# One output half of eight samples per PSUM bank: main matmuls of 512 columns, and three masks per round

## The edit

A bank now holds one output half of eight samples. A unit is six matmuls of 512 columns instead of twelve of 256, but a group's `x` must be there as a whole, in both feature halves and in both split parts, before either of its units can start; the early waits by unit become waits by group, and unit 0's columns are split as well, since unit 1 uses them. The first load is 256 KB instead of two of 128 KB. The four column tiles of `ranks` now hold pairs of two groups, and each output half needs all four pairs in row tiles of its own, so `mask_z` writes `z` three times: once straight (128 partitions), and twice over 64 partitions with the halves exchanged. The last unit is still worked in two halves, now of samples.

```diff
-BANK = C * UN
+BANK = GB * F
...
-        z = [sb(f"z{s}", [P, 2 * PAIR], F32) for s in range(2)]
+        z = [sb(f"z{s}", [P, PAIRS * PAIR], F32) for s in range(2)]
...
-            for g, piece in ((0, "x00"), (0, "x01"), (0, "x1"), (1, "x0")):
+            for g, piece in ((0, "x0"), (0, "x1"), (1, "x0")):
                 load_piece(g, piece)
...
             for c in range(C):
                 split_w(c)
-            for u in (1, 2):
-                split_x_unit(u)
+                split_x_unit(c)
+            split_x_unit(2)
...
-                nc.vector.tensor_tensor(z[k % 2][:, :], pz[:, 0:2 * PAIR],
+                nc.vector.tensor_tensor(z[k % 2][:, 0:2 * PAIR], pz[:, 0:2 * PAIR],
                                         mask[:, :, :, :].rearrange("p g b f -> p (g b f)"),
                                         ALU.mult).then_inc(z_ready, 1)
+                for half in range(2):
+                    near, far = slice(half * 64, (half + 1) * 64), slice((1 - half) * 64, (2 - half) * 64)
+                    nc.vector.tensor_tensor(z[k % 2][near, 2 * PAIR:], pz[far, 0:2 * PAIR],
+                                            mask[far, :, :, :].rearrange("p g b f -> p (g b f)"),
+                                            ALU.mult).then_inc(z_ready, 1)
...
-            def main_pass(u, n, c, o):
+            def main_pass(u, n, c):
                 w, x = PASSES[n]
-                unit, lo, _ = unit_of(u)
-                at = unit % 2 * BANK + c * UN
-                return nc.tensor.matmul(py[u % BANKS][:, o * UN:(o + 1) * UN], w[:, c, o * P:(o + 1) * P],
-                                        x[unit // 2 % XR][:, at:at + UN],
-                                        start=u < LATE_BIAS and (n, c, o) == (0, 0, 0), stop=False,
-                                        skip_group_check=True)
+                unit, lo, hi = unit_of(u)
+                g, o = unit // C, unit % C
+                return nc.tensor.matmul(y_of(u), w[:, c, o * P:(o + 1) * P],
+                                        x[g % XR][:, c * BANK + lo:c * BANK + hi],
+                                        start=u < LATE_BIAS and (n, c) == (0, 0), stop=False, skip_group_check=True)
...
             def wait_x(g):
-                pe.wait_ge(x_lo_ready, 2 * g + 1)
+                pe.wait_ge(x_lo_ready, 2 * (g + 1))
...
-                    for o in range(C):
-                        nc.tensor.matmul(py[0][:, o * UN:(o + 1) * UN], w_raw[:, c, o * P:(o + 1) * P],
-                                         x_unit(0, c * UN, (c + 1) * UN), start=(c, o) == (0, 0), stop=False,
-                                         skip_group_check=True)
+                    pe.wait_ge(landed[0][f"x{c}"], 16)
+                    nc.tensor.matmul(y_of(0), w_raw[:, c, 0:P], x_unit(c), start=c == 0, stop=False,
+                                     skip_group_check=True)
...
-                pe.wait_ge(z_ready, k + 1)
-                for n in range(2):
-                    for o in range(C):
-                        for tile in range(TILES):
-                            u = TILES * k + tile
...
+                pe.wait_ge(z_ready, 3 * (k + 1))
+                for layer in range(PAIRS):
+                    for tile in range(TILES):
+                        g, o = 2 * k + tile % 2, tile // 2
+                        pair = (layer + 2 * o) % PAIRS
+                        u = C * g + o
...
             first_unit()
-            early_unit(1).then_inc(main_done, 1)
-            early_unit(2)
-            early_unit(3).then_inc(main_done, 1)
+            wait_x(0)
+            pe.wait_ge(w_lo_ready, C)
+            unit(1).then_inc(main_done, 1)
+            main(1)
             ranks(0)
-            early_unit(4)
+            wait_x(2)
+            unit(4)
             ranks(1)
```

More of the change, by code:

```diff
@@ L16 @@
 G = B // GB
-UB = 4
-UN = UB * F
-BANK = C * UN
+BANK = GB * F
 PAIR = 2 * F
+PAIRS = GB // 2
 TILES = 4
@@ L24 @@
 IN_LEN = X_LEN + V_LEN + U_LEN
-PIECES = {"x00": (0, UN), "x01": (UN, UN), "x0": (0, BANK), "x1": (BANK, BANK), "v": (X_LEN, V_LEN),
-          "u": (X_LEN + V_LEN, U_LEN)}
+PIECES = {"x0": (0, BANK), "x1": (BANK, BANK), "v": (X_LEN, V_LEN), "u": (X_LEN + V_LEN, U_LEN)}
 EARLY = 4
@@ L43, in unit_of @@
         return u, 0, BANK
-    return UNITS - 2, (u - UNITS + 2) * UN, (u - UNITS + 3) * UN
+    return UNITS - 2, (u - UNITS + 2) * BANK // 2, (u - UNITS + 3) * BANK // 2
 def low_rank_layer(nc, packed, wT, bias_in, out):
@@ L63, in low_rank_layer @@
         x_lo = [sb(f"x_lo{s}", [P, X_LEN], F32R) for s in range(XR)]
-        z = [sb(f"z{s}", [P, 2 * PAIR], F32) for s in range(2)]
+        z = [sb(f"z{s}", [P, PAIRS * PAIR], F32) for s in range(2)]
         cond_fc = sb("cond_fc", [P, C * B + C], F32)
-        bias = sb("bias", [P, 2 * G, C, UB], F32)
+        bias = sb("bias", [P, G, C, GB], F32)
         blocks = sb("blocks", [P, GB], F32)
@@ L107, in x_unit, with v_of, u_of @@
             return raw[u // 2][:, u % 2 * BANK + lo:u % 2 * BANK + hi]
[L109 to L118, removed]
+        def v_of(g, c, pair):
+            at = X_LEN + (c * PAIRS + pair) * PR
+            return raw[g][:, at:at + PR]
+        def u_of(k, tile, layer):
+            at = X_LEN + V_LEN + layer % 2 * P
+            return raw[2 * k + layer // 2][PR * tile:PR * (tile + 1), at:at + P]
         def f32(ap):
@@ L128, in bias_of @@
             unit, lo, hi = unit_of(u)
-            return (bias[:, unit, lo // UN:hi // UN, :].rearrange("p c b -> p (c b)")
+            return (bias[:, unit // C, unit % C, lo // F:hi // F]
                     .unsqueeze(2).to_broadcast([P, (hi - lo) // F, F]))
@@ L260, in split_x_unit @@
                 cols = slice(u % 2 * BANK, (u % 2 + 1) * BANK)
-                dve.wait_ge(x_hi_ready, u)
+                dve.wait_ge(x_hi_ready, u + 1)
                 nc.vector.tensor_tensor(x_lo[u // 2 % XR][:, cols], x_unit(u), f32(x_hi[u // 2 % XR][:, cols]),
@@ L265, in split_x @@
             def split_x(g):
-                dve.wait_ge(x_hi_ready, 2 * g + 1)
+                dve.wait_ge(x_hi_ready, 2 * (g + 1))
                 nc.vector.tensor_tensor(x_lo[g % XR][:, :], x_of(g), f32(x_hi[g % XR][:, :]),
@@ L299, in _ @@
                 split_w(c)
-            for u in (1, 2):
-                split_x_unit(u)
+                split_x_unit(c)
+            split_x_unit(2)
             dve.wait_ge(bias_landed, 16)
             nc.vector.tensor_tensor(
-                bias[:, :, :, :], cond_fc[:, 0:C * B].rearrange("p (u c b) -> p u c b", c=C, b=UB),
-                cond_fc[:, C * B:].unsqueeze(1).unsqueeze(3).to_broadcast([P, 2 * G, C, UB]),
+                bias[:, :, :, :], cond_fc[:, 0:C * B].rearrange("p (g c b) -> p g c b", c=C, b=GB),
+                cond_fc[:, C * B:].unsqueeze(1).unsqueeze(3).to_broadcast([P, G, C, GB]),
                 ALU.add).then_inc(bias_ready, 1)
@@ L351, in first_unit @@
                     pe.wait_ge(w_landed[c], 16)
-                    pe.wait_ge(landed[0][f"x0{c}"], 16)
-                    for o in range(C):
-                        nc.tensor.matmul(py[0][:, o * UN:(o + 1) * UN], w_raw[:, c, o * P:(o + 1) * P],
-                                         x_unit(0, c * UN, (c + 1) * UN), start=(c, o) == (0, 0), stop=False,
-                                         skip_group_check=True)
+                    pe.wait_ge(landed[0][f"x{c}"], 16)
+                    nc.tensor.matmul(y_of(0), w_raw[:, c, 0:P], x_unit(c), start=c == 0, stop=False,
+                                     skip_group_check=True)
             def unit(u):
                 wait_seed(u)
-                _, lo, hi = unit_of(u)
                 for c in range(C):
                     for n in range(len(PASSES)):
-                        for o in range(lo // UN, hi // UN):
-                            last = main_pass(u, n, c, o)
-                return last
[L367 to L371, removed]
+                        last = main_pass(u, n, c)
+                return last
             def main(g):
@@ L380, in ranks @@
                 for g in (2 * k, 2 * k + 1):
-                    for piece in early_x(g) + ("v",) if g < EARLY else ("all",):
+                    for piece in (("x0", "x1", "v") if g < EARLY else ("all",)):
                         pe.wait_ge(landed[g][piece], 16)
                 if k >= 1:
-                    pe.wait_ge(z_ready, k)
-                for n in range(2):
+                    pe.wait_ge(z_ready, 3 * k)
+                for layer in range(2):
                     for c in range(C):
                         for tile in range(TILES):
[L388 to L391, removed]
+                            g, pair = 2 * k + tile % 2, tile // 2 * 2 + layer
+                            at = c * BANK + pair * PAIR
+                            last = nc.tensor.matmul(pz[PR * tile:PR * (tile + 1), layer * PAIR:(layer + 1) * PAIR],
+                                                    v_of(g, c, pair), x_of(g)[:, at:at + PAIR],
```

(43 more changed lines are left out.)

## What the kernel has to compute

```python
def layer(x, u, v, b, W, fc_bias):          # B = 128 samples, F = 64, IN = OUT = 256, R = 16
    z1 = einsum('bfi,bir->bfr', x, v[:, 0]) / 256
    z = einsum('bfr,bor->bfo', z1, u[:, 0]) / 16
    y = einsum('bfi,oi->bfo', x, W) + fc_bias + z + b
    return gelu(y, approximate=False)
x = x + layer(x, side, side, cond[:, None, :], W, fc_bias)
```

## Where the time went without the edit

| | us |
|---|---|
| median of three runs (lowest to highest) | 76.62 (76.43 to 77.15) |
| the profiled execution | 76.53 |
| its span, first to last instruction | 74.8 |
| TensorE matmuls busy | 69.7 (93%) |
| weight loads busy | 63.2 (84%) |
| ScalarE busy | 50.5 (67%) |
| VectorE busy | 45.8 (61%) |
| main matmuls, 3 x 124 of 128x256 | 26.5 + 25.3 + 25.3, means 292, 283 and 283 ns |
| one mask, 128x256, x8 | 0.423 |
| chain that ended last | TensorE 69%, sync queue 11%, DMA 10%, ScalarE 3%, VectorE 2% |

### Its profile

The page is one execution under the profiler, slowest core; times in us unless marked ns, Lnnn a source line. Parts: engine busy times, 40 slices in busy tenths (PEclk is TensorE's granted clock), DMA queues, the critical chain, the costliest instruction groups (busy, mean ns, idle before and its releaser), DMA issues.

```text
span 74.8 us, 2111 instructions
## 1 busy us (share of the span) xinstructions
PE 69.7 (93%) x899; PEld 63.2 (84%) x899; DVE 45.8 (61%) x70; ACT 50.5 (67%) x87; POOL 0.7 (1%) x7
## 2 busy tenths in 40 slices
PE   3999999999899999999999999999999999999900
PEld 1377998989788999899989998999989998999900
DVE  3146363827996669464973498267936496474840
ACT  0755699109897899189945997389908993685510
POOL 3000000000000000000000000000000000000000
PEclk9999999999999999999999999999999999999999
DMA  0899999899999999999999897817060516027494
GB/s 3 286 309 354 360 389 291 319 404 413 414 418 424 373 425 408 431 406 422 324 383 364 325 280 257 365 71 287 11 278 9 241 39 280 0 120 287 188 385 149
DMA packets 7209, 21.50 MB, mean 287 GB/s; under 512 B 800, under 2 KB 2720, under 8 KB 7200
## 3 DMA queue, kind: packets, MB, share of 16 engines
q1 hardware_dynamic: 6912, 21.11, 74.8%
q10 hardware_dynamic: 288, 0.26, 1.0%
HBM read 12.98 MB, written 8.39 MB: 286 GB/s over the span
## 4 chain that ended last, share of the span: by engine, by line
PE 69%; SPq 11%; DMA 10%; ACT 3%; DVE 2%; issue 1%; ACTq 0%
PE py L337 50%; PE py L407 10%; SPq L141 10%; DMA raw<-packed 10%; PE pz L389 8%; DVE raw L286 2%; ACT x_hi L203 1%; ACT py L218 1%; ACT py L211 1%; SPq L149 1%; ACTq L202 0%
## 5 line engine op out<-in xcount | busy, mean ns | idle before, releaser
L286 DVE TENSOR_TENSOR raw<-py,raw 128x512 f32<-128x512 f32 (+1 forms) x33 | 20.8, 668 | 9.8 <-ACT py L218 9.7
L337 PE MATMUL py<-x_hi,w_hi 128*128 128x256 f32 x124 | 26.5, 292 | 0.2 <-ACT py L211 0.2
L337 PE MATMUL py<-x_lo,w_hi 128*128 128x256 f32 x124 | 25.3, 283 | 0.0
L337 PE MATMUL py<-x_hi,w_lo 128*128 128x256 f32 x124 | 25.3, 283 | 0.0
L218 ACT ACTIVATE py<-py 128x512 f32<-128x512 f32 (+1 forms) x33 | 17.4, 558 | 11.1 <-PE py L407 10.1
L337 PEld LDWEIGHTS py<-x_hi,w_hi 128*128 128x128 f32 x124 | 19.4, 191 | 1.7 <-ACT py L211 0.4
L337 PEld LDWEIGHTS py<-x_hi,w_lo 128*128 128x128 f32 x124 | 19.4, 192 | 0.0
L337 PEld LDWEIGHTS py<-x_lo,w_hi 128*128 128x128 f32 x124 | 19.4, 191 | 0.0
L211 ACT COPY py<-bias 128x512 f32<-128x512 f32 (+1 forms) x31 | 16.9, 572 | 3.0 <-DVE raw L286 1.9
L267 DVE TENSOR_TENSOR x_lo<-raw,x_hi 128x1024 fp32r<-128x1024 f32 x12 | 14.6, 1217 | 5.5 <-ACT x_hi L203 5.5
L203 ACT CAST x_hi<-raw 128x1024 fp32r<-128x1024 f32 x12 | 12.5, 1043 | 3.6 <-DMA raw<-packed 3.6
(11 more groups left out here) (17 smaller groups left out, 6.7 us busy)
## 6 DMA issues: line engine op xcount, KB each, us to landing
raw<-packed SPq DMA_DIRECT2D x12, 768.0 KB, 8.9
outT<-raw SPq DMA_DIRECT2D x15, 512.0 KB, 5.2
raw<-packed SPq DMA_DIRECT2D x7, 256.0 KB, 4.9
raw<-packed SPq DMA_DIRECT2D x10, 128.0 KB, 4.4
w_raw<-wT ACTq DMA_DIRECT2D x2, 128.0 KB, 2.9
outT<-raw SPq DMA_DIRECT2D x1, 256.0 KB, 2.4
outT<-raw SPq DMA_DIRECT2D x2, 128.0 KB, 2.4
cond_fc<-bias_in SPq DMA_DIRECT2D x1, 129.0 KB, 3.9
```

What stands on the lines that cost most here:

```text
L286: nc.vector.tensor_tensor(x, y_of(u), x, ALU.add).then_inc(added, 1)
L337: return nc.tensor.matmul(py[u % BANKS][:, o * UN:(o + 1) * UN], w[:, c, o * P:(o + 1) * P], x[unit // 2 % XR][:, at:at + UN], start=u < L ...
```

## Forecast, written ahead of the run

TensorE was taken to set the time, through the pace of the main matmuls and delays at its start. 76.6 us, less 3.6 for wider matmuls, plus 1.3 at the start, gave 74.3 us, range 73.0 to 75.8.

## On the chip

Run time went down by 0.74%.

The changed kernel takes 76.05 us (75.86 to 76.32), beside 76.81 us (75.91 to 77.29) for the kernel before in the same comparison: ratio 0.9926, 95% interval 0.9904 to 0.9947. It is faster by 0.7%; 3% was forecast. The profiled execution's span went from 74.8 to 74.4 us.

The account below looks back on a forecast made before the run.

Parts of the forecast that it names:

- The width: Main matmuls: one of 512 columns replaces two of 256, 0.24 becoming 0.215 to 0.227 us; 3.6 us saved over 180 pairs.
- its lower end: Low end of the saving forecast for the 180 main matmul pairs: 2.3 us, of 2.3 to 4.5.
- The start: Unit 2 waits for the low part of its group's second half, some 1.1 us later; 1.3 us charged in all.
- Unit 7, put 0.6 us later: Seed check at 19.91 us, put 0.6 us later behind two more masks and later biases.
- a recovery of TensorE: At the seed at 19.91 us, TensorE recovers part of the start's delay; no separate size given.
- The masks: Two further masks, 0.85 us of VectorE per round, fit its 1.29 us idle in steady rounds and cost nothing there.
- The way named to a slower kernel: Main matmuls paced per column: 512 take 0.24 us, nothing saved, 1.3 us start loss stays: 77.9 us; slower by over 1%: 0.06.

## Looking back

### Why the prediction was wrong

The forecast was 74.3 us (73.0 to 75.8): 3.6 us saved by wider main matmuls, 1.3 us lost at the start, nothing lost to the masks. Measured: 76.05 us, 0.76 us less than the kernel before, outside the range.

**The main cause of the outcome.** The change wins about 1.5 us by issuing half as many main matmuls, and gives most of it back because whole groups of `x` must be split before TensorE's third unit can start. With the 512-column matmuls cut back into pairs of 256 and all else kept, the kernel took 77.49 us, 1.44 us more by the medians and 1.6 us (2.1%) by the ratios to the kernel before. With one cast moved ahead of one bias seed, so that unit 2 starts at 8.95 instead of 10.07 us, it took 74.84 us, 1.21 us less by the medians and 0.9 us (1.2%) by the ratios. The ratios are the better measure: the kernel before took 76.81 us beside the changed kernel and 76.53 us beside these two. In the two profiled executions the account closes: unit 7 begins 0.9 us later, from there to the end it takes 53.6 instead of 54.9 us, and the spans, 74.4 and 74.8 us, differ by what is left, 0.4 us.

**The width: the step that failed.** The 13 ns by which 256 columns exceed their streaming time were taken for a weight load that wider matmuls hide, because the 512-column fills with zeros at the start followed each other with no extra. That priced the saving at 20 ns a pair (3.6 us over 180 pairs), 0.48 us in a steady round of 24; the round lost 0.23 us, from 5.94 to 5.71 us in the chain. The fills were bfloat16, and at 0.43 us each they ran at half the pace of later bfloat16 matmuls (0.216 us). A float32r matmul keeps a fixed 13 ns beside its columns: from start to start it takes 0.120 us for 256, 0.173 for 384 and 0.227 for 512 in the later part of a round, so 128 columns more add 0.053 to 0.054 us, and 0.013 us is left at no columns. Half the weight columns left a round at 5.67 us and one unchanging operand at 5.66, while bfloat16 of the same shape took 5.29. So of the two times 13 ns in a pair the width saves one at best, 2.3 us over 180 pairs: what the forecast had as its lower end is the most that the width can give. Right behind a finish the distance is up to 0.24 us, which brings the saving down to 0.23 us / 24 = 9.6 ns a pair; 180 pairs give 1.7 us, beside the 1.4 to 1.6 measured by undoing the width. With 1.6 us in place of 3.6 the forecast's sum is 76.3 us, beyond the 75.8 where its range ended. The Trainium skill, page "TensorE: Matmul & The Clock Gate", section "Back-to-back issue gap", gives N/2.4 + 2.5 ns for an isolated matmul, 216 ns at 512 columns, and calls that too much for a stream of them. In the streams here bfloat16 matmuls of 512 columns do lie 0.216 us apart; for float32r the trace shows 0.227 us, and the measurement decides.

**The start: right in its mechanism, about right in size.** A loss of 1.3 us was charged because unit 2 must wait for the low part of the group's second half. It began 1.23 us later (10.07 against 8.84 us). Unit 7, put 0.6 us later, began 0.92 us later (20.83 against 19.91). Removing the wait gained 1.21 us by the medians and 0.9 us by the ratios. That 0.31 us were made up by unit 7 was forecast as a recovery of TensorE, but it came mostly from elsewhere. In the kernel before, unit 7 waited for its seed and began 0.60 us after the start of unit 6's last pair, where a pair takes 0.24; in the changed kernel it is 0.35 us after the last matmul, where one takes 0.23. So 0.24 of the 0.31 us are a shorter wait for the seed. That seed stood behind a cast of `x` whose load let it begin only at 16.98 us, and at 14.80 us in the changed kernel, which has one load fewer ahead in the queue; whether that is why it landed earlier was not tried.

**The masks: right for the rounds.** They were said to fall into VectorE's idle time. In a steady round VectorE's wait ahead of the residual shrinks from 1.29 to 0.39 us and the residual is not moved; with only one mask the kernel took 75.87 us, its interval overlapping that of the changed kernel. What they may cost, 0.2 us by the medians, lies at the start: the masks of the first round end at 15.59 us, just ahead of the matmuls that wait for them (15.74), and the first bias is added behind those of the second.

**The way named to a slower kernel** was a pace strictly per column, with nothing saved. 384 columns at 0.173 us, not 0.170 (three quarters of 0.227), speak for a fixed part and against that.

### What to carry to other kernels

A matmul's extra beside its columns should be read from a stream of the same type at another width: the bfloat16 fills here, which showed no extra, said nothing of the 13 ns of float32r. Merging tiles to issue fewer, wider instructions also merges their waits, so look in the trace at the first unit that must now wait for two inputs; here the order of one cast and one seed decided over 0.9 to 1.2 of some 1.5 us won. Added work on a side engine can be nearly free, as 7 us of it cost about 0.2 us here, where it ends ahead of that engine's next release.

### What was not expected of the hardware

- The two masks over 64 partitions took 423 ns each, as long as the one over 128: half the partitions save nothing.
- float32r carries 13 ns per matmul that does not depend on the width (256, 384, 512 columns), and neither halving the weight columns nor repeating one operand removed it. What in the engine it is stays open.
- Right behind each finish the 512-column float32r matmuls lie up to 0.24 us apart and later 0.227. With one mask instead of three the round stayed at 5.71 us, so the masks are not the reason. bfloat16 matmuls in the same place had no slower stretch: 24 of them with changing operands lay (5.35 - 0.38)/23 = 0.216 us apart. What else it hangs on stays open.
